# Three stages of a graph network's first layer: gathers and knot tables moved into the sort, a scatter split over two stages

### What is the reference?

```python
def spline_conv(x, edge_index, pseudo, W, root, bias):      # K = 5, W is (25, 64, 64)
    src, dst = edge_index
    xk = einsum('ni,kio->nko', x, W)
    v = pseudo * (K - 1); bot = floor(v); frac = v - bot     # pseudo = edge_attr_2
    for s0 in (0, 1):
        for s1 in (0, 1):                                    # four knots around each edge's point
            basis = (frac[:, 0] if s0 else 1 - frac[:, 0]) * (frac[:, 1] if s1 else 1 - frac[:, 1])
            idx = clip(bot[:, 0] + s0, 0, K - 1) + K * clip(bot[:, 1] + s1, 0, K - 1)
            msg += basis[:, None] * xk[src, idx]
    agg = segment_max(msg, dst, N)                           # -inf becomes 0
    return agg + x @ root + bias

h = relu(spline_conv(x, edge_index, edge_attr_2, W1, root1, bias1))
out = spline_conv(h, edge_index, edge_attr_2, W2, root2, bias2)
```

### Which lines change?

- The rows of x for layer 0's first message stage go into a table on chip, `xrows`, with a place for every column; no ring. 152 of the 196 gathers are issued by GpSimd within the sort, 44 at the beginning of the message stage.
- The knot tables lose their stage. Their VectorE work stands ahead of the sort's first step, their transposes run on TensorE beside the first steps, and ScalarE copies one of the 25 packs out after its copy of each of the steps 3 to 27; three PSUM buffers instead of four.
- The message stage scatters two columns of places after each group (98 in all), and `hidden` scatters the other 98 and reads the table.
- The second message stage is as before.

```diff
-def sort_edges(nc, T, N, key_src, ...):
+def sort_edges(nc, A, E, T, N, key_src, ..., hatT, hat1, ahead):
...
+        basis = Basis(s, A, E, T, hatT, hat1, ident)
...
         def _(pool):
             nc.gpsimd.iota(bits[:, 0:1], ...).then_inc(s_row, 1)
+            ahead.issue(pool, 0, IN_SORT)                  # IN_SORT = 152
...
         def _(sp):
+            basis.sync(sp)
             sp.wait_ge(s_z, 1)
             n = zero_fill(sp, zeroed, z, s_zeroed)
...
         def _(pe):
+            basis.tensor(nc, pe)
             for n, (k, j, crosses, c) in enumerate(steps):
...
                     nc.scalar.activation(b[1 - n % 2][:, :], b[n % 2][:, :], ACT.Copy).then_inc(s_kept, 1)
+                if 3 <= n < 3 + basis.NB:
+                    basis.scalar(nc, act, n - 3)
...
+            basis.begin(nc)
             nc.vector.memset(z[:, :], 0.0).then_inc(s_z, 1)
...
             dve.wait_ge(s_packed, 4)
+            basis.vector(nc, dve)
...
+class Ahead:
+    BLOCK = 28
+    def issue(self, pool, lo, hi):
+        nc = self.nc
+        last = pool.to_reg(self.N - 1)
+        for at in range(lo, hi):
+            nc.gpsimd.indirect_dma_start(
+                out=self.out[:, at, :], out_offset=None, in_=self.table[:, :],
+                in_offset=bass.IndirectOffsetOnAxis(ap=self.idx[:, at:at + 1], axis=0),
+                bounds_check=last, oob_is_err=False).then_inc(self.s_rows[at // self.BLOCK], 16)
+    def wait(self, eng, at):
+        eng.wait_ge(self.s_rows[at // self.BLOCK], 16 * self.BLOCK)
...
 def spline_messages(...)
+            if ahead:
+                ahead.issue(pool, IN_SORT, T)
+                for g in range(NG):
+                    scatter(g)
+                    places.some(pool, WITH_SCATTER * g, WITH_SCATTER * (g + 1))     # WITH_SCATTER = 2
+            else:
+                for g in range(LEAD):
+                    gather(g)
...
             def turn(g):
-                r = g % RING
-                pe.wait_ge(s_rows[r], 16 * GR * (g // RING + 1))
+                r = g if ahead else g % RING
+                if ahead:
+                    ahead.wait(pe, g * GR)
...
 class Places:
-    def issue(self, pool):
+    def some(self, pool, lo, hi):
         nc = self.nc
         last = pool.to_reg(self.N - 1)
-        for at in range(T):
+        for at in range(lo, hi):
             nc.gpsimd.indirect_dma_start(...).then_inc(self.s_placed, 16)
-        pool.wait_ge(self.s_placed, 16 * T)
+        self.done = hi
+    def issue(self, pool):
+        self.some(pool, self.done, self.T)
+        pool.wait_ge(self.s_placed, 16 * self.T)
...
-            basis_tables(nc, A, E, T, hatT, hat1, ident)
```

More of the change, by code:

```diff
@@ L245 @@
 WIDE = 256
+IN_SORT = 152
 PAD_A = float(PAD_KEY * 256)
@@ L264, in exchange_steps, with sort_edges @@
     return steps
-def sort_edges(nc, T, N, key_src, dst, etype, ident, zeroed, low, high, keyS, srcS, dstS, typS):
+def sort_edges(nc, A, E, T, N, key_src, dst, etype, ident, zeroed, low, high, keyS, srcS, dstS, typS, hatT, hat1, ahead):
     steps = exchange_steps()
@@ L447, in _ @@
                                  v[full * T:E].rearrange("(p t) -> p t", p=1)).then_inc(s_in, 16)
[L451 to L538, removed]
@@ new lines, with __init__, sync, begin @@
+class Basis:
+    BUFS = 3
+    def __init__(self, s, A, E, T, hatT, hat1, ident):
+        self.A, self.E, self.T, self.hatT, self.hat1, self.ident = A, E, T, hatT, hat1, ident
+        self.NB = -(-T // 8)
+        self.attr = s.sb("attr", [P, T, 2])
+        self.lowi = s.sb("lowi", [P, T, 2], I32)
+        self.low = s.sb("low", [P, T, 2])
+        self.frac = s.sb("frac", [P, T, 2])
+        self.knot = s.sb("knot", [P, T, 2])
+        self.tmp = s.sb("tmp", [P, T, 2])
+        self.hat0 = s.sb("hat0", [P, T, K])
+        self.left = s.sb("left", [P, T, K])
+        self.parts = s.sb("parts", [P, T, 3 * K], BF16)
+        self.identb = s.sb("identb", [P, P], BF16)
+        self.psT = [s.ps(f"psT{h}", [3 * K, 8, P], BF16) for h in range(self.BUFS)]
+        self.s_mem, self.s_in, self.s_dve, self.s_id = s.sem("bmem"), s.sem("bin"), s.sem("bdve"), s.sem("bid")
+        self.s_split, self.s_turned, self.s_copied = s.sem("bsplit"), s.sem("bturned"), s.sem("bcopied")
+    def sync(self, sp):
+        A, E, T, attr = self.A, self.E, self.T, self.attr
+        full, rest = E // T, E - E // T * T
+        sp.wait_ge(self.s_mem, 1)
+        v = A["edge_attr_2"]
+        sp.dma_start(attr[0:full, :, :], v[0:full * T, :].rearrange("(p t) f -> p t f", t=T)).then_inc(self.s_in, 16)
+        if rest:
+            sp.dma_start(attr[full:full + 1, 0:rest, :],
+                         v[full * T:E].rearrange("(p t) f -> p t f", p=1)).then_inc(self.s_in, 16)
+    def begin(self, nc):
+        nc.vector.memset(self.attr[:, :, :], 0.0).then_inc(self.s_mem, 1)
+        nc.vector.tensor_copy(self.identb[:, :], self.ident[:, :]).then_inc(self.s_id, 1)
+    def vector(self, nc, dve):
+        attr, low, lowi, frac, knot, tmp = self.attr, self.low, self.lowi, self.frac, self.knot, self.tmp
+        hat0, hat1, left, parts = self.hat0, self.hat1, self.left, self.parts
+        st = Steps(dve, self.s_dve)
+        dve.wait_ge(self.s_in, 32 if self.E % self.T else 16)
+        st.link(nc.vector.tensor_scalar(attr[:, :, :], attr[:, :, :], float(K - 1), None, ALU.mult))
+        st.link(nc.vector.tensor_copy(lowi[:, :, :], attr[:, :, :]))
+        st.link(nc.vector.tensor_copy(low[:, :, :], lowi[:, :, :]))
+        st.link(nc.vector.tensor_tensor(tmp[:, :, :], low[:, :, :], attr[:, :, :], ALU.is_gt))
+        st.link(nc.vector.tensor_tensor(low[:, :, :], low[:, :, :], tmp[:, :, :], ALU.subtract))
+        st.link(nc.vector.tensor_tensor(frac[:, :, :], attr[:, :, :], low[:, :, :], ALU.subtract))
+        for upper in range(2):
+            st.link(nc.vector.tensor_scalar(knot[:, :, :], low[:, :, :], float(upper), 0.0, ALU.add, ALU.max))
+            st.did(nc.vector.tensor_scalar(knot[:, :, :], knot[:, :, :], float(K - 1), None, ALU.min))
+            if not upper:
+                st.link(nc.vector.tensor_scalar(tmp[:, :, :], frac[:, :, :], -1.0, 1.0, ALU.mult, ALU.add))
+            st.wait()
+            part = frac if upper else tmp
+            for d, hat in enumerate((hat0, hat1)):
+                for a in range(K):
+                    if upper:
+                        st.link(nc.vector.scalar_tensor_tensor(low[:, :, d], knot[:, :, d], float(a),
+                                                               part[:, :, d], ALU.is_equal, ALU.mult))
+                        st.link(nc.vector.tensor_tensor(hat[:, :, a], hat[:, :, a], low[:, :, d], ALU.add))
+                    else:
+                        st.did(nc.vector.scalar_tensor_tensor(hat[:, :, a], knot[:, :, d], float(a),
+                                                              part[:, :, d], ALU.is_equal, ALU.mult))
+            st.wait()
+        st.link(nc.vector.tensor_copy(parts[:, :, 0:K], hat0[:, :, :]))
+        st.link(nc.vector.tensor_tensor(left[:, :, :], hat0[:, :, :], parts[:, :, 0:K], ALU.subtract))
+        st.link(nc.vector.tensor_copy(parts[:, :, K:2 * K], left[:, :, :]))
+        nc.vector.tensor_tensor(parts[:, :, 2 * K:3 * K], left[:, :, :], parts[:, :, K:2 * K],
+                                ALU.subtract).then_inc(self.s_split, 1)
+    def tensor(self, nc, pe):
+        pe.wait_ge(self.s_id, 1)
+        pe.wait_ge(self.s_split, 1)
+        for b in range(self.NB):
+            if b >= self.BUFS:
+                pe.wait_ge(self.s_copied, b - self.BUFS + 1)
+            for t in range(b * 8, min(b * 8 + 8, self.T)):
+                ins = nc.tensor.transpose(self.psT[b % self.BUFS][:, t - b * 8, :], self.parts[:, t, :], self.identb[:, :])
+            ins.then_inc(self.s_turned, 1)
+    def scalar(self, nc, act, b):
+        n = min(8, self.T - b * 8)
+        act.wait_ge(self.s_turned, b + 1)
+        nc.scalar.activation(self.hatT[:, b * 8 * P:(b * 8 + n) * P],
+                             self.psT[b % self.BUFS][:, 0:n, :].rearrange("k g p -> k (g p)"),
+                             ACT.Copy).then_inc(self.s_copied, 1)
@@ new lines, with __init__ @@
+class Ahead:
+    BLOCK = 28
+    def __init__(self, nc, T, N, table, idx, out):
+        self.nc, self.T, self.N, self.table, self.idx, self.out = nc, T, N, table, idx, out
+        self.s_rows = [nc.alloc_semaphore(name=f"ahead{b}") for b in range(T // self.BLOCK)]
+    def issue(self, pool, lo, hi):
[8 more added lines that the diff above has]
+        eng.wait_ge(self.s_rows[at // self.BLOCK], 16 * self.BLOCK)
@@ L578, in scatter_chunks, with spline_messages @@
         pool.wait_ge(s_sent[h], 16 * G * (C // 2))
-def spline_messages(nc, name, W, table, width, N, T, tab, hatT, hat1, ident, ptr, dense, ends, byD):
+def spline_messages(nc, name, W, table, width, N, T, tab, hatT, hat1, ident, ptr, dense, ends, byD, ahead=None, places=None):
     NG = T // GR
@@ L589, in spline_messages @@
```

(50 more changed lines are left out.)

### What did one profiled run look like?

The page is one execution under the profiler, slowest core; times in us unless marked ns, Lnnn a source line. Parts: engine busy times, 40 slices in busy tenths (PEclk is TensorE's granted clock), DMA queues, the critical chain, the costliest instruction groups (busy, mean ns, idle before and its releaser), DMA issues. The chain is left out here.

```text
span 8182.7 us, 60050 instructions
## 1 busy us (share of the span) xinstructions
PE 2930.3 (36%) x12038; PEld 2003.5 (24%) x12038; DVE 3843.0 (47%) x11048; ACT 2782.9 (34%) x8873; POOL 4642.1 (57%) x4606
## 2 busy tenths in 40 slices
PE   0598349932553013233552012241000005687000
PEld 0344324432432012233441012241000004454000
DVE  7354325476225642255226542275342127577357
ACT  2355225556113432244215332252000007343036
POOL 0377677765773577713771777704777750675720
PEclk9899779865555555565555555565555557787555
DMA  3011501185111332264111422184231127221133
GB/s 136 20 37 36 199 20 37 37 192 141 25 24 45 96 78 47 47 200 143 24 24 64 92 67 48 44 271 142 44 50 37 35 68 214 52 49 33 49 132 130
DMA packets 597092, 660.58 MB, mean 81 GB/s; under 512 B 370160, under 2 KB 439058, under 8 KB 596764
## 3 DMA queue, kind: packets, MB, share of 16 engines
q1 hardware_dynamic: 451660, 501.94, 19.3%
q0 software_dynamic: 145104, 155.24, 10.7%
HBM read 363.35 MB, written 302.63 MB: 81 GB/s over the span
## 5 line engine op out<-in xcount | busy, mean ns | idle before, releaser
L1954 POOL DMA_INDIRECT step_rows<-EG,ptrS x784 | 795.1, 1014 | 248.2 <-issue 197.0
L696 PE MATMUL spline_psV<-spline_Wr,spline_scaled 128*128 128x320 f32 (+1 forms) x2352 | 827.5, 480 | 0.0
L2010 ACT ACTIVATE step_share<-step_run,rz 128x64 f32<-128x64 f32 x2352 | 591.9, 335 | 451.4 <-DVE step_run L2052 451.4
L719 ACT ACTIVATE spline_tmp<-spline_psV,hat 128x64 f32<-128x64 f32 x1960 | 421.9, 337 | 447.9 <-PE spline_psV L696 447.9
L2036 DVE SCALAR_TENSOR_TENSOR step_rows<-hdst,step_rows 128x256 f32<-128x256 f32 x392 | 149.3, 423 | 896.1 <-DMA step_rows<-EG,ptrS 896.1
L2240 DVE SCALAR_TENSOR_TENSOR deg_run<-deg_run,tabD_keep,deg_rows 128x64 f32<-128x64 f32 x585 | 167.8, 287 | 681.9 <-DMA deg_rows<-EG,ptrD 507.3
L696 PEld LDWEIGHTS spline_psV<-spline_Wr,spline_scaled 128*128 128x128 f32 (+1 forms) x2352 | 397.2, 195 | 362.3 <-issue 240.1
L557 POOL DMA_INDIRECT att_rs<-HH,att_islot x392 | 402.8, 1027 | 142.8 <-issue 120.4
L557 POOL DMA_INDIRECT att_rd<-HH,att_islot x392 | 401.1, 1023 | 133.0 <-issue 110.9
L653 POOL DMA_INDIRECT byD<-spline_run,tabD_endown x392 | 391.6, 999 | 138.6 <-issue 113.0
L2185 POOL DMA_INDIRECT deg_rows<-EG,ptrD x392 | 399.3, 1019 | 123.9 <-issue 118.9
(11 more groups left out here) (632 smaller groups left out, 9257.2 us busy)
## 6 DMA issues: line engine op xcount, KB each, us to landing
EG<-step_share SPq DMA_DIRECT2D x196, 256.0 KB, 2.1
byD<-sort_z SPq DMA_DIRECT2D x25, 528.0 KB
hidden_agg<-byD SPq DMA_DIRECT2D x25, 528.0 KB, 8.2
H<-hidden_hrow SPq DMA_DIRECT2D x25, 528.0 KB, 7.3
HH<-nfirst_rout SPq DMA_DIRECT2D x25, 528.0 KB, 2.9
HH<-nent_rout SPq DMA_DIRECT2D x25, 528.0 KB
runs<-spline_run SPq DMA_DIRECT2D x98, 132.0 KB, 1.7
byS<-sort_z SPq DMA_DIRECT2D x25, 512.0 KB
```

The lines of the kernel that those rows point to most:

```text
L696: ins = nc.tensor.matmul(psV[q % 2][:, j, 0:K * D], scaled[0:k, g % 2, c, t * P:(t + 1) * P], Wr[0:k, c, :, :].rearrange("k b o -> k (b o) ...
L719: nc.scalar.activation(tmp[:, q % 2, j, b, :], psV[q % 2][:, j, b * D:(b + 1) * D], ACT.Copy, scale=hat1[:, 2 * q + j, b:b + 1]).then_inc( ...
L1954: nc.gpsimd.indirect_dma_start(out=rows[:, r, t, :], out_offset=None, in_=EG[:, :], in_offset=bass.IndirectOffsetOnAxis(ap=ptrS[:, at:at + ...
L2010: nc.scalar.activation(share[:, q, t, hd * D:(hd + 1) * D], run[:, q, t, hd * D:(hd + 1) * D], ACT.Copy, scale=rz[:, g * GR + t, hd:hd + 1 ...
```

### What were the times without the change?

| what | value |
|---|---|
| time, median of 3 runs | 8187.78 us (8184.23 to 8223.08) |
| the profiled execution's own time, its span | 8184.4 us, 8182.7 us |
| busy: GpSimd, VectorE, TensorE, ScalarE | 57%, 47%, 36%, 34% |
| sort: its first GpSimd operation, the first one of the tables after it | 38.13, 204.49 |
| knot tables: first operation, first one of the stage after | 239.03, 295.52 |
| layer 0's messages: first gather, last scatter | 298.35, 828.4 |
| `hidden`: first place scattered, first operation of the stage after | 851.22, 1126.38 |

### What was expected?

The prediction took GpSimd to pace layer 0's messages before, TensorE after, and GpSimd alone to hold the end of `hidden`. Gains of 20 + 30 + 126 = 176 us gave 8188 - 176 = 8012 us, 8 times in 10 between 7985 and 8050.

### What happened to the run time?

New time over old: 0.9741, so faster.

| | before | changed |
|---|---|---|
| time, median of 4 runs each | 8186.0 us (8181.1 to 8223.1) | 7982.8 us (7975.1 to 7985.9) |
| profiled execution, its span | 8184.4, 8182.7 us | 7980.6, 7978.8 us |
| ratio to before, 95% interval | | 0.9741 [0.9711, 0.977] |

The kernel is 2.6% faster.

A forecast was written before the change was run, and what follows sets the result against it.

The forecast's parts named there:

- 20 from the knot tables: Knot-table stage of 56.5 us goes; its work returns in the sort, about 30 us plus 6 of delay: gain about 20 us.
- 30 from the messages: Layer 0's messages: pace passes from GpSimd, 10.49 us a group, to TensorE, 9.25; end near 792 instead of 822.
- 126 from `hidden`: In `hidden`, GpSimd alone holds the end; 98 of 196 places leave at 1.287 us each, gain 126 us.
- The strongest way to the other side: Sort: gathers at 3.0 us instead of 1.30 would end it near 495; kernel about 8267 us; slower given 0.02.

### Why was the prediction right in kind and wrong in size?

The kernel became 203 us faster (8186.0 to 7982.8 us), and the main cause is the stage `hidden`: GpSimd's scatter of 196 columns of places (one indirect DMA each) alone held its end, 135 us after ScalarE's last work. With 98 of them moved to the message stage it went from 275.2 to 140.5 us, and with these 98 put back alone it took 274.2 us and the kernel 8113.8. That is 134 of the 204 us that the profiles differ by.

The forecast was 176 us less in three terms, 20 from the knot tables, 30 from the messages, 126 from `hidden`.

- **`hidden`: right, 9 us too small.** The forecast took 1.287 us for one place, the distance of two near the stage's end, after the loads and stores were done. Over the stage it is 1.334 us: 196 places took 261.5 us before, and the 98 that are left took 131.3, 130.2 us less. The rest, 4.5 us, is the end of the stage, 13.7 us from the last place to the next stage before and 9.2 after.
- **Messages: the change of pace was right, the start was the failed step.** The stage became 58.8 us shorter where 30 were forecast. That GpSimd set the pace at 10.49 us a group and TensorE would set it at 9.25 is what happened: over the second half of the stage GpSimd now idles 1.82 us in each group, and putting the places back into `hidden` shortened the message stage by 3.3 us only. From the sixth pair of columns to VectorE's last running maximum the profiles differ by 468.2 - 432.9 = 35.3 us, where 30 were forecast. The forecast let the stage start as before, so a quicker start stood at nothing in its sum. The sixth pair came 23 us sooner after the stage's beginning: TensorE's first transposes of gathered rows come 5.3 instead of 9.5 us after the stage begins, since the rows wait on chip and only the weights are to load (4.2 us); the 2.5 us of waiting for the second group's rows are gone; and one pair instead of five ran at half clock (the rest, some 16 us).
- **The change does not ensure those 16 us; as far as these runs show they are luck.** The twelve matmuls of a pair of columns take 7.5 us at half clock and 4.1 at full. The first fast pair came 52 to 59 us after the stage's beginning in the kernel before, in the kernel with only the knots moved, and in a second profiled execution of the changed kernel itself; it came after 15 to 25 us in the first profile of the changed kernel and in four variants of it. Knot transposes just ahead, in a stage of their own, did not bring a slow start, and late rows for the second group did not either, in one execution each. The second message stage, which is the same in all these kernels, had its first fast pair after 21 to 56 us. The two kernels that gather through the ring were both slow at the start of the first stage, and of six profiles of kernels with the rows on chip one was; so these runs do not exclude that the change makes a quick start more frequent. In the second execution of the changed kernel the message stage was 16.7 us longer. A pair of profiles, one with a slow start and one with a quick one, shows about 16 us that the next pair need not show. In the second comparison, with the kernel before at 8179.7 us, the changed kernel took 7995.9: 184 us less, and inside the forecast's range.
- **Knot tables: right direction, half the size, 10.7 us net instead of 20.** VectorE's part was overestimated: it ended its work in the sort at 236.6 us, not 240; it had waited 7.1 us for the attributes where up to 10 were allowed. What the forecast had wrong is GpSimd's end, which it put at 236, ahead of VectorE, with nothing behind it. The 152 gathers ran to 241.6, 5 us past VectorE, and the next stage began 8.2 us after the last one. With 140 gathers in the sort GpSimd ended 9.8 us before VectorE, the next stage followed VectorE within a microsecond, and the sort was 13.7 us shorter; with none the next stage followed VectorE as closely. So the tail is paid only where GpSimd's gathers end last.
- **The strongest way to the other side did not happen**: at 3.0 us for each gather beside the zero fill (the clearing of node tables in DRAM during the sort) and the busy VectorE the kernel would have taken 8267 us. The gathers took the usual 1.30 us with the gap after them for the most part, a few up to 2.0; 152 took 203 us instead of 198.

What would have been right: 26 us for the knots less 15 for what the gathers add to the sort, 42 for the messages, 135 for `hidden`, 188 in all, with a clock that may add 16. The errors on the knots, 9 us too much, and on `hidden`, 9 too little, cancelled each other, and that is luck too. The range of 65 us around one number was made without the term of the clock. What decides how long a start stays at half clock is open; these runs show of two candidates only, the clock fallen just ahead and the wait for rows, that neither is enough by itself.

The Trainium skill's page "TensorE: Matmul & The Clock Gate" says in its Part 1, on the clock gate, that the clock is throttled by default and released by activity, and that the transition is run-variable for one and the same kernel. The runs agree on both: in all eight profiles the first four transposes of the first message stage take 1.03 us, at half clock, against 0.63 later; and full clock came 16.9 and 51.8 us after the stage's beginning in two executions of one program, in which TensorE had then worked for 10.7 and 45.5 us. Its caveat there, that the recorded clock events have been seen to be unreliable, holds here too: in the second execution the granted clock reads 1.00 over a stretch in which a pair takes 7.5 us, while the kernel before shows 0.50 for the same 7.5 us. So the starts were judged here by the durations of equal matmuls, not by the clock column.

### What carries over to other kernels?

Look for the engine that is alone at the end of a stage: how long ago the others finished is the most that giving its work to a stage where it idles can gain there, and half of that work was two thirds of this result. When one engine's pace is relieved, take the next engine's uninterrupted sequence for the new pace, not the work that was removed: 152 gathers of 1.30 us left the message stage, 98 places came in, and past its start the stage became shorter by the difference of two paces, 35 us. Reckon the start of such a stage by itself: what the first transposes wait for there had changed, and the forecast left it out. Let work that is put beside a longer stage end before that stage does, by more than its own tail (8.2 us here), and read two executions of one program before a difference of some 16 us at a cold TensorE start is put down to a change.

### What did the runs show of the hardware?

- After a run of indirect DMAs on GpSimd, the barrier into the next stage opened 8.18 us after the last one's row had ended, at the end of the sort in five profiles, whether VectorE ended 34 us before GpSimd, 5 us before or 0.2 us after it; it was hidden where VectorE ended 9.8 us after GpSimd (the next stage 0.61 us after VectorE with 140 gathers). Where gathers were missing from the sort it did not appear. What the time is made of is not shown.
- TensorE's half-clock start in one stage was over 51.8 us after the stage's beginning in one execution and 16.9 in another, with the same instructions and its rows present in both. In the second message stage, the same in all kernels, that took 21 to 56 us in eight profiles.
- Indirect DMAs lost little beside the zero fill, which kept the DMA engines full (share 1.03, 403 GB/s, from 44 to 110 us): the mean over the sort's gathers is 203.0 / 152 = 1.34 us, against 1.30 in an undisturbed stretch.
